# Combining four expert rows in a mixture-of-experts block: four scaled sums per tile, or one product and one reduction per group of tiles

## The chip, the core and the metric

The kernel runs on one core of a Trainium2 chip. The metric is the device time of one execution in microseconds (us), as the median of several runs; lower is better. The engines named below are TensorE (PE in the profile, its weight loads PEld), VectorE (DVE), ScalarE (ACT), GpSimd (POOL) and SyncE (SP). A row such as "SPq" is the queue on which an engine issues DMAs.

## The reference: what is computed

```python
x = x + layernorm(scan_block(layernorm(x)))         # first half, unchanged here
x = x + layernorm(moe(layernorm(x)))                # second half

def moe(x):                                         # T tokens, H = 128, E = 32 experts, K = 4
    scores = sigmoid(x @ gate_w.T)
    _, topk_ids = top_k(scores + e_bias, K)
    topk_w = take_along_axis(scores, topk_ids)
    topk_w = topk_w / sum(topk_w)                   # four weights per token
    a = silu(x @ w1[e]) * (x @ w3[e])               # for each chosen expert e
    out = sum over the four chosen e of topk_w[e] * (a @ w2[e])
    return out
```

The input is 16 x 256 x 128 float32, so 4096 tokens of 128 channels: 32 tiles of 128 tokens. The change touches only the last sum, the weighted one over a token's four experts.

## The kernel before

**Tiles, groups, halves.** The 32 tiles are worked on in groups of `GT` = 4 tiles; there are `G` = 8 groups, and two halves of 4 groups each. Every engine runs a program of its own; semaphores join them. Nothing is reordered by a scheduler: the order on each engine is the order of the code.

**Scatter, experts, gather.** After the scan block, each group's tokens get their four experts and weights (`wt_all`). POOL then writes each tile's rows four times into a DRAM buffer sorted by expert (`xs`, line 305, 128 indirect DMAs), one DMA per tile and choice. The experts' loop (lines 385 to 415, 667 to 700, 838 to 885) reads blocks of that buffer, runs the three matrix products and stores the results to a second buffer (`ys`). When a half's results are stored, POOL gathers them back (line 316): for each group, for each choice k, for each tile, one indirect DMA brings 128 rows of 128 floats into `yk`. These too are 128 DMAs, 16 per group. In the last group each k has a semaphore of its own (`s_last[k]`), in the others one semaphore counts all 16 (`s_yk[g]`).

**The finish.** Lines 419 to 451 (ACT) and 706 to 751 (DVE) do, group by group:

1. `first_choice(g)` on ACT: four ACTIVATEs, one per tile, write `yk[k=0] * weight` to one of three buffers (`mix`, `xn`, `hn`, by g modulo 3).
2. `combine(g)` on DVE: for k = 1, 2, 3 and each of four tiles one SCALAR_TENSOR_TENSOR adds `yk[k] * weight` to it: twelve instructions of 128 x 128.
3. Layer norm: DVE's statistics (lines 456, 461), a square root on ACT (line 449), reciprocal and shift on DVE (lines 708, 712), the scaling `norm_last` on ACT (line 440), the residual sum `add_last` on DVE (line 717), the store by SP (line 255).

The steps of two groups are interlaced: `inverse(g - 1)` and `shift_last(g - 1)` stand in `combine(g)` behind k = 1 and k = 2, and `add_last(g - 1)` behind the statistics of group g. DVE and ACT reach the finish only after both halves of the experts' loop, since each engine's program is serial. POOL runs no arithmetic in it; it issues gathers.

Of the kernel before, what the change touches and what calls it, by code (L numbers as in the profile page):

```python
# [5 lines left out]
ALU = mybir.AluOpType  # L6
ACT = mybir.ActivationFunctionType
AX_X = mybir.AxisListType.X
# [5 lines left out]
P = 128  # L14
EPS = 1e-5
K = 4
GT = 4
# [6 lines left out]
def sandwich_kernel(nc: bass.Bass, x, Wi, bi, Wr, br, cap, gate_w, w1, w3, w2, e_bias, out, xs, ys):  # L24
    B, T, C = x.shape
    E, _, I = w1.shape
    TILES = B * T // P
    G = TILES // GT
    GH = G // HALVES
    TH = TILES // HALVES  # L30
# [11 lines left out]
    with ExitStack() as ctx:  # L42
        def sb(name, shape, dt=F32):
            return ctx.enter_context(nc.sbuf_tensor(name, shape, dt))

        def sem(name):
            return ctx.enter_context(nc.semaphore(name))
# [26 lines left out]
        th_all, wt_all = sb("th_all", [P, TILES, E]), sb("wt_all", [P, TILES, K])  # L74
# [36 lines left out]
        yk = [sb(f"yk{h}", [P, TH, K, C]) for h in range(HALVES)]  # L111
        mix = [sb("mix", [P, GT, C]), xn, hn]
# [26 lines left out]
        v_weigh, v_wt = sem("v_weigh"), sem("v_wt")  # L139
# [8 lines left out]
        s_yk, s_last = [sem(f"s_yk{g}") for g in range(G - 1)], [sem(f"s_last{k}") for k in range(K)]  # L148
        l_mix, a_first, c_ve, c_std, c_rstd, c_shift, a_last, c_fin = (sem(n) for n in (
            "l_mix", "a_first", "c_ve", "c_std", "c_rstd", "c_shift", "a_last", "c_fin"))  # L150
# [171 lines left out]
        def _(act):  # L322
# [98 lines left out]
            def first_choice(g):  # L421

                h, b = int(g >= GH), g % 3
                act.wait_ge(v_wt, g + 1)
                if g >= 3:
                    act.wait_ge(c_fin, g - 2)
                if g == G - 1:
                    act.wait_ge(s_last[0], 16 * GT)
                else:
                    act.wait_ge(s_yk[g], 16 * GT * K)  # L430
                for j in range(GT):
                    t = g * GT + j
                    ins = act.activation(mix[b][:, j, :], yk[h][:, t - h * TH, 0, :], ACT.Identity, scale=wt_all[:, t, 0:1])  # L433
                ins.then_inc(a_first, 1)

            def norm_last(g):
                b = g % 3
                act.wait_ge(c_shift, g + 1)
                for j in range(GT):
                    ins = act.activation(mix[b][:, j, :], mix[b][:, j, :], ACT.Identity,  # L440
                                         bias=shift3[:, g % 2, j:j + 1], scale=rstd3[:, g % 2, j:j + 1])
                ins.then_inc(a_last, 1)

            for g in range(G):
                first_choice(g)
                if g:
                    norm_last(g - 1)
                act.wait_ge(c_ve, g + 1)
                act.activation(std3[:, g % 2, :], mv3[:, g % 2, :, 1], ACT.Sqrt, bias=eps_c[:]).then_inc(c_std, 1)
# [3 lines left out]
        def _(dve):  # L453
            def bn(source, st):
                for j in range(GT):
                    ins = dve.bn_stats(st[:, j, :], source(j))  # L456
                return ins

            def aggregate(st, mv):
                for j in range(GT):  # L460
                    ins = dve.bn_aggr(mv[:, j, :], st[:, j, :])
                return ins
# [243 lines left out]
            def inverse(g):  # L706
                dve.wait_ge(c_std, g + 1)
                dve.reciprocal(rstd3[:, g % 2, :], std3[:, g % 2, :]).then_inc(c_rstd, 1)

            def shift_last(g):  # L710
                dve.wait_ge(c_rstd, g + 1)
                dve.scalar_tensor_tensor(out=shift3[:, g % 2, :], in0=mv3[:, g % 2, :, 0], scalar=-1.0,
                                         in1=rstd3[:, g % 2, :], op0=ALU.mult, op1=ALU.mult).then_inc(c_shift, 1)

            def add_last(g):
                dve.wait_ge(a_last, g + 1)
                dve.tensor_tensor(x_sb[:, g * GT:(g + 1) * GT, :], mix[g % 3][:], x_sb[:, g * GT:(g + 1) * GT, :],
                                  ALU.add).then_inc(c_fin, 1)

            def combine(g, h):  # L720

                b = g % 3
                dve.wait_ge(a_first, g + 1)
                for k in range(1, K):
                    if g == G - 1:
                        dve.wait_ge(s_last[k], 16 * GT)
                    if k > 1:
                        dve.wait_ge(l_mix, g * K + k - 1)
                    for j in range(GT):
                        t = g * GT + j  # L730
                        ins = dve.scalar_tensor_tensor(out=mix[b][:, j, :], in0=yk[h][:, t - h * TH, k, :],  # L731
                                                       scalar=wt_all[:, t, k:k + 1], in1=mix[b][:, j, :],
                                                       op0=ALU.mult, op1=ALU.add)
                    ins.then_inc(l_mix, 1)
                    if k == 1 and g:
                        inverse(g - 1)
                    if k == 2 and g:
                        shift_last(g - 1)
                dve.wait_ge(l_mix, g * K + K - 1)
                bn(lambda j: mix[b][:, j, :], st3).then_inc(l_mix, 1)  # L740
                if g:
                    add_last(g - 1)
                dve.wait_ge(l_mix, g * K + K)
                aggregate(st3, mv3[:, g % 2, :, :]).then_inc(c_ve, 1)

            for g in range(G):
                combine(g, int(g >= GH))
# [178 lines left out]
```

## Time and profile before

| | us |
|---|---|
| median of 3 runs | 389.22 |
| lowest, highest | 388.41, 390.21 |
| profiled execution | 389.71 |
| its span, first to last instruction | 387.8 |
| POOL busy | 253.9 (65%) |
| DVE busy | 219.6 (57%) |
| ACT busy | 200.8 (52%) |
| PE busy | 199.7 (51%) |

The profile shows one execution. Times within it are counted from the first instruction. "Busy" counts instructions alone; an engine can be short of busy because it waits for another one ("<-DVE ..." names which) or because it has a fixed gap ahead of each instruction in which it waits for nothing the profile shows ("<-issue"). So an engine with 65% busy can still be the one that never rests.

### The profile page before, as it was taken

How to read it: one execution, taken by the hardware profiler on the slowest of the kernel's cores; microseconds unless marked ns; L12 is line 12 of the kernel's file. 1: busy time of each engine (PE TensorE's matmuls, PEld its weight loads, DVE VectorE, ACT ScalarE, POOL GpSimd, SP SyncE). 2: the span in 40 equal slices, each digit the busy share in tenths (PEclk: the TensorE clock that was granted, in tenths of full speed). 3: DMA queues.
4: the chain of work that ended last, by engine and by line, in shares of the span. 5: the costliest groups of instructions: out<-in, count | busy, mean ns of one | idle time of the engine just before them, and what ended most of it. 6: DMA issues, size and time to landing. Idle time of an engine off the chain costs nothing.

```text
span 387.8 us, 6157 instructions
## 1 busy us (share of the span) xinstructions
PE 199.7 (51%) x1309; PEld 169.6 (44%) x1310; DVE 219.6 (57%) x961; ACT 200.8 (52%) x493; POOL 253.9 (65%) x292
## 2 busy tenths in 40 slices
PE   1546347436634469999995289999980000000000
PEld 0124225314523359989984179999870000000000
DVE  3256777876787625788543027887446865050524
ACT  6877887797765236656652046666544442020412
POOL 3000077777777777777777777777777777777770
PEclk9995666566565559999999579999996555555555
DMA  4999996111111146777764358888853333222211
GB/s 124 322 298 288 284 305 172 47 55 49 54 49 47 56 143 173 207 221 209 218 185 140 94 136 216 216 223 225 220 147 78 79 101 83 52 76 54 80 50 59
DMA packets 86074, 56.59 MB, mean 146 GB/s; under 512 B 8960, under 2 KB 81952, under 8 KB 86048
## 3 DMA queue, kind: packets, MB, share of 16 engines
q1 hardware_dynamic: 56096, 29.01, 27.1%
q0 software_dynamic: 8192, 16.79, 15.6%
q10 hardware_dynamic: 21760, 10.49, 9.3%
q8 instruction: 10, 0.16, 0.2%
q14 instruction: 16, 0.13, 0.1%
HBM read 25.86 MB, written 30.41 MB: 145 GB/s over the span
## 4 chain that ended last, share of the span: by engine, by line
POOL 48%; PE 19%; issue 18%; ACT 6%; DMA 4%; DVE 3%; SPq 1%; POOLq 1%; ACTq 0%; DVEq 0%
POOL xs_dram L305 32%; POOL yk L316 16%; PE bank L862 7%; PE bank L879 4%; PE bank L871 2%; PE bank L857 2%; ACT xn L326 1%; DMA xb<-xs_dram 1%; PE bank L791 1%; DMA x_sb<-in_L_attn_x_dram 1%; ACT hn L326 1%; DMA yk<-ys_dram,row_ys 1%; DMA ys_dram<-yb 1%; ACT L339 1%; DMA xs_dram<-xn_all,row_xs 1%
## 5 line engine op out<-in xcount | busy, mean ns | idle before, releaser
L305 POOL DMA_INDIRECT xs_dram<-xn_all,row_xs x128 | 127.1, 993 | 83.5 <-DVE row_xs L566 44.8
L316 POOL DMA_INDIRECT yk<-ys_dram,row_ys x128 | 123.4, 964 | 39.0 <-issue 38.7
L862 PE MATMUL bank<-w,xbT 128*128 x320 | 69.2, 341 | 0.4 <-ACT xbT L399 0.4
L677 DVE TENSOR_TENSOR act_a<-silu,bank 128x192 f32<-128x192 f32 x80 | 28.4, 355 | 60.7 <-ACT silu L402 57.1
L862 PEld LDWEIGHTS bank<-w,xbT 128*128 128x128 f32 x320 | 53.0, 200 | 1.1 <-issue 0.8
L399 ACT COPY xbT<-bank 128x256 f32<-128x256 f32 x80 | 29.7, 373 | 40.6 <-PE bank L857 40.1
L879 PE MATMUL bank<-w2s,aT 96*128 x320 | 49.6, 277 | 0.1
L879 PEld LDWEIGHTS bank<-w2s,aT 96*128 96x128 f32 x320 | 42.0, 191 | 1.4 <-issue 1.2
L857 PE MATMUL bank<-ident,xb 128*128 128x128 f32 x160 | 34.0, 291 | 14.8 <-DMA xb<-xs_dram 13.3
L402 ACT ACTIVATE silu<-bank 128x192 f32<-128x192 f32 x80 | 26.5, 331 | 26.5 <-PE bank L862 25.8
L682 DVE COPY yb<-bank 128x256 f32<-128x256 f32 x80 | 34.0, 425 | 5.7 <-PE bank L879 4.7
L871 PE MATMUL bank<-ident,act_a 128*96 128x128 f32 x160 | 31.3, 278 | 1.6 <-issue 1.3
L406 ACT COPY aT<-bank 96x256 f32<-96x256 f32 x80 | 28.9, 361 | 3.2 <-PE bank L871 2.3
L857 PEld LDWEIGHTS bank<-ident,xb 128*128 128x128 f32 x160 | 21.2, 149 | 17.4 <-DMA xb<-xs_dram 15.5
L771 PE MATMUL bank<-base,ones 128*128 128x32 f16 x32 | 4.1, 193 | 36.3 <-DVE mask L531 36.3
L871 PEld LDWEIGHTS bank<-ident,act_a 128*96 128x96 f32 x160 | 20.0, 129 | 6.2 <-issue 2.8
L791 PE MATMUL bank<-ident,xn 128*128 128x128 f32 x32 | 8.9, 433 | 24.0 <-ACT xn L326 24.0
L771 PEld LDWEIGHTS bank<-base,ones 128*128 128x128 f16 x32 | 3.1, 104 | 41.5 <-DVE mask L531 41.5
L731 DVE SCALAR_TENSOR_TENSOR mix<-yk,wt_all,mix 128x128 f32<-128x128 f32 x36 | 10.3, 347 | 18.4 <-ACT mix L433 18.3
L731 DVE SCALAR_TENSOR_TENSOR xn<-yk,wt_all,xn 128x128 f32<-128x128 f32 x36 | 10.3, 348 | 14.4 <-DMA yk<-ys_dram,row_ys 11.0
L791 PEld LDWEIGHTS bank<-ident,xn 128*128 128x128 f32 x32 | 5.7, 217 | 27.1 <-ACT xn L326 27.1
L456 DVE BATCH_NORM_STATS2 st<-x_sb 128x6 f32<-128x128 f32 x64 | 13.9, 280 | 4.6 <-DMA x_sb<-in_L_attn_x_dram 4.6
(163 smaller groups left out, 396.5 us busy)
## 6 DMA issues: line engine op xcount, KB each, us to landing
xb<-xs_dram SPq DMA_DIRECT2D x160, 64.0 KB
ys_dram<-yb ACTq DMA_DIRECT2D x80, 128.0 KB
xs_dram<-zeros SPq DMA_DIRECT2D x2, 2048.0 KB, 13.5
ys_dram<-zeros SPq DMA_DIRECT2D x2, 2048.0 KB, 11.8
x_sb<-in_L_attn_x_dram SPq DMA_DIRECT2D x8, 256.0 KB, 5.4
xs_dram<-xn_all,row_xs POOLq DMA_INDIRECT x128, 2.3
yk<-ys_dram,row_ys POOLq DMA_INDIRECT x128, 2.5
out_dram<-x_sb SPq DMA_DIRECT2D x8, 256.0 KB, 2.3
```

The source lines that it names most:

```text
L305: pool.indirect_dma_start(out=xs[h], out_offset=bass.IndirectOffsetOnAxis(ap=row_xs[:, j, k:k + 1], axis=0), in_=xn2_all[:, j, :], in_offs ...
L316: pool.indirect_dma_start(out=yk[h][:, j - h * TH, k, :], out_offset=None, in_=ys[h], in_offset=bass.IndirectOffsetOnAxis(ap=row_ys[:, j, ...
L399: act.copy(xbT[:, p, :, :].rearrange("c b t -> c (b t)"), ps_xbT[p][:, 0:2 * P]).then_inc(b_xc[h], 1)
L402: act.activation(silu[:, o, :, :], ps_gu[o][:, 0:4 * I].rearrange("t (b w i) -> t b w i", b=2, w=2)[:, :, 0, :], ACT.Silu).then_inc(b_silu ...
L406: act.copy(aT[:, p, :, :].rearrange("i b t -> i (b t)"), ps_aT[p][0:I, 0:2 * P]).then_inc(b_aTc[h], 1)
L677: dve.tensor_tensor(act_a[:, o, :, :], silu[:, o, :, :], ps_gu[o][:, 0:4 * I].rearrange("t (b w i) -> t b w i", b=2, w=2)[:, :, 1, :], ALU ...
L682: dve.tensor_copy(yb[:, (i + 1) % BODY, :, :].rearrange("t b c -> t (b c)"), ps_y[o][:, 0:2 * P]).then_inc(b_yc[h], 1)
L731: ins = dve.scalar_tensor_tensor(out=mix[b][:, j, :], in0=yk[h][:, t - h * TH, k, :], scalar=wt_all[:, t, k:k + 1], in1=mix[b][:, j, :], o ...
L857: ins = pe.transpose(ps_xbT[p][:, b * P:(b + 1) * P], xb[:, 2 * i + b, :], ident[:])
L862: ins = pe.matmul(ps_gu[o][:, b * 2 * I:(b + 1) * 2 * I], xbT[:, o, b, :], w13[:, bass.ds(expert(i - 1, b), 1), :, :].rearrange("c a w i - ...
L871: ins = pe.transpose(ps_aT[p][0:I, b * P:(b + 1) * P], act_a[:, p, b, :], ident[:])
L879: ins = pe.matmul(ps_y[o][:, b * P:(b + 1) * P], aT[:, o, b, :], w2s[:, bass.ds(expert(i - 3, b), 1), :].rearrange("i a c -> i (a c)"), st ...
```

## The change

For groups 0 to 6 `first_choice` is no longer called. `combine(g)` now waits itself for the group's gathers and its weights. One TENSOR_TENSOR over all four tiles and all four choices (128 x 2048) multiplies `yk` in place by the weights, broadcast over the 128 channels. `inverse(g - 1)` and `shift_last(g - 1)` follow. One TENSOR_REDUCE then adds the four choices, reading `yk` with the choice as the innermost index (a step of 128 floats) and writing 128 x 512. The statistics and the rest stay. The last group, g = 7, keeps its old form: `first_choice` on ACT and twelve SCALAR_TENSOR_TENSORs.

```diff
             for g in range(G):
-                first_choice(g)
+                if g == G - 1:
+                    first_choice(g)
                 if g:
                     norm_last(g - 1)
...
             def combine(g, h):
 
                 b = g % 3
-                dve.wait_ge(a_first, g + 1)
+                rows = yk[h][:, g * GT - h * TH:(g + 1) * GT - h * TH, :, :]
+                if g < G - 1:
+
+                    dve.wait_ge(v_wt, g + 1)
+                    dve.wait_ge(s_yk[g], 16 * GT * K)
+                    dve.tensor_tensor(rows, rows, wt_all[:, g * GT:(g + 1) * GT, :].unsqueeze(3).to_broadcast([P, GT, K, C]),
+                                      ALU.mult).then_inc(l_mix, 1)
+                    if g:
+                        inverse(g - 1)
+                        shift_last(g - 1)
+                    dve.wait_ge(l_mix, g * K + 1)
+                    dve.tensor_reduce(mix[b][:], rows.rearrange("p j k c -> p j c k"), AX_X, ALU.add).then_inc(l_mix, K - 2)
+                else:
+                    dve.wait_ge(a_first, 1)
                 for k in range(1, K):
-                    if g == G - 1:
-                        dve.wait_ge(s_last[k], 16 * GT)
+                    if g < G - 1:
+                        continue
+                    dve.wait_ge(s_last[k], 16 * GT)
                     if k > 1:
                         dve.wait_ge(l_mix, g * K + k - 1)
```

DVE's program for group 5, before (`hn` is this group's buffer, `xn` that of group 4, x3 means three more of the same, "waits" names semaphores):

```order
L731 SCALAR_TENSOR_TENSOR hn<-yk1,wt_all,hn 128x128 [waits a_first]
L731 SCALAR_TENSOR_TENSOR hn<-yk1,wt_all,hn 128x128 x3
L708 RECIPROCAL rstd3<-std3 128x4 [waits c_std]
L731 SCALAR_TENSOR_TENSOR hn<-yk1,wt_all,hn 128x128 [waits l_mix]
L731 SCALAR_TENSOR_TENSOR hn<-yk1,wt_all,hn 128x128 x3
L712 SCALAR_TENSOR_TENSOR shift3<-mv3,rstd3 128x4 [waits c_rstd]
L456 BN_STATS st3<-hn 128x6 [waits l_mix]
L717 TENSOR_TENSOR x_sb<-xn,x_sb 128x512 [waits a_last]
L461 BN_AGGR mv3<-st3 128x2 [waits l_mix]
```

The same place in the changed kernel:

```order
L725 TENSOR_TENSOR yk1<-yk1,wt_all 128x2048 [waits s_yk5,v_wt]
L705 RECIPROCAL rstd3<-std3 128x4 [waits c_std]
L709 SCALAR_TENSOR_TENSOR shift3<-mv3,rstd3 128x4 [waits c_rstd]
L731 TENSOR_REDUCE hn<-yk1 128x512 [waits l_mix]
L453 BN_STATS st3<-hn 128x6 [waits l_mix]
L714 TENSOR_TENSOR x_sb<-xn,x_sb 128x512 [waits a_last]
L458 BN_AGGR mv3<-st3 128x2 [waits l_mix]
```

DVE's first instruction of the group waits for the gathers (`s_yk5`) instead of for ACT (`a_first`), twelve instructions have become two, and both steps of group 4's norm stand between the product and the sum.

ACT's program around group 6, before:

```order
L449 ACTIVATE std3<-mv3,eps_c 128x4 [waits c_ve]
L433 ACTIVATE mix<-yk1,wt_all 128x128 [waits s_yk6,c_fin,v_wt]
L433 ACTIVATE mix<-yk1,wt_all 128x128 x3
L440 ACTIVATE hn<-hn,shift3,rstd3 128x128 [waits c_shift]
L440 ACTIVATE hn<-hn,shift3,rstd3 128x128 x3
```

and in the changed kernel:

```order
L446 ACTIVATE std3<-mv3,eps_c 128x4 [waits c_ve]
L436 ACTIVATE hn<-hn,shift3,rstd3 128x128 [waits c_shift]
L436 ACTIVATE hn<-hn,shift3,rstd3 128x128 x3
```

The four scaled copies and their wait for the gathers have left ACT's program; the order of what is left is the same.

## Rows read from the trace of the kernel before

**Rows 1.** The page: the chain that ended last, and POOL's two groups.

```profile
POOL 48%; PE 19%; issue 18%; ACT 6%; DMA 4%; DVE 3%; SPq 1%; POOLq 1%; ACTq 0%; DVEq 0%
...
L305 POOL DMA_INDIRECT xs_dram<-xn_all,row_xs x128 | 127.1, 993 | 83.5 <-DVE row_xs L566 44.8
L316 POOL DMA_INDIRECT yk<-ys_dram,row_ys x128 | 123.4, 964 | 39.0 <-issue 38.7
```

**Rows 2.** Lines of POOL, 292 to 388 us; then min/median/max of all gathers (ns).

```profile
L316 POOL DMA_INDIRECT yk<-ys_dram,row_ys x68 | 65.7, 967 | 20.7 <-issue 20.4 <-DMA ys_dram<-yb 0.3
...
L316 POOL DMA_INDIRECT yk<-ys_dram,row_ys x128: 943/947/1391, 215.3 to 376.4; - x128
```

**Rows 3.** Timeline (start us, duration us) of DVE and POOL: indirect DMAs that took longer.

```profile
244.07 0.68 DVE L624 TENSOR_TENSOR hot<-val_all,top_rows 128x512 f16<-128x512 f32 x1
244.21 1.36 POOL L316 DMA_INDIRECT yk<-ys_dram,row_ys  x1 [0.30 <-issue]
...
310.01 0.68 DVE L717 TENSOR_TENSOR x_sb<-xn,x_sb 128x512 f32<-128x512 f32 x1
310.31 1.20 POOL L316 DMA_INDIRECT yk<-ys_dram,row_ys  x1 [0.30 <-issue]
...
316.83 0.67 DVE L717 TENSOR_TENSOR x_sb<-hn,x_sb 128x512 f32<-128x512 f32 x1
316.94 1.39 POOL L316 DMA_INDIRECT yk<-ys_dram,row_ys  x1 [0.31 <-issue]
...
365.08 1.02 POOL L316 DMA_INDIRECT yk<-ys_dram,row_ys  x1 [0.30 <-issue]
```

**Rows 4.** Timeline: gathers beside a reduction and beside the scaled sums.

```profile
247.15 0.68 DVE L633 TENSOR_REDUCE wsel<-picked 128x16 f32<-128x512 f32 x1
247.41 0.95 POOL L316 DMA_INDIRECT yk<-ys_dram,row_ys  x1 [0.30 <-issue]
...
294.96 1.06 POOL L316 DMA_INDIRECT yk<-ys_dram,row_ys  x1 [0.31 <-issue]
```

**Rows 5.** Groups by line and shape (busy us, mean ns): rows that price the new instructions.

```profile
L508 DVE TENSOR_TENSOR x_sb<-x_sb,hn 128x512 f32<-128x512 f32 x8 | 5.6, 700 | 6.7 <-ACT hn L326 6.7
L633 DVE TENSOR_REDUCE wsel<-picked 128x16 f32<-128x512 f32 x8 | 5.4, 676 | 0.0
L557 DVE TENSOR_REDUCE add<-mask 128x32 f32<-128x128 f16 x8 | 2.9, 362 | 0.0
L555 DVE TENSOR_TENSOR val_all<-bank,mask 128x128 f32<-128x128 f32 x8 | 2.3, 284 | 0.8 <-PE bank L776 0.8
L717 DVE TENSOR_TENSOR x_sb<-mix,x_sb 128x512 f32<-128x512 f32 x3 | 2.0, 673 | 0.0
```

**Rows 6.** Timeline: DVE's last copy of the experts' loop, and POOL's next gather.

```profile
290.11 0.42 DVE L682 COPY yb<-bank 128x256 f32<-128x256 f32 x1 [0.35 <-PE bank L879]
...
291.20 0.94 POOL L316 DMA_INDIRECT yk<-ys_dram,row_ys  x1 [0.30 <-issue]
```

**Rows 7.** Timeline: group 5's last gather and ACT's start behind it.

```profile
336.25 0.95 POOL L316 DMA_INDIRECT yk<-ys_dram,row_ys  x1 [0.30 <-issue]
...
338.89 1.28 ACT L433 ACTIVATE hn<-yk,wt_all 128x128 f32<-128x128 f32 x4 [13.61 <-DMA yk<-ys_dram,row_ys]
```

**Rows 8.** Timeline: group 6's finish, the last gather, and the end.

```profile
358.99 1.28 ACT L433 ACTIVATE mix<-yk,wt_all 128x128 f32<-128x128 f32 x4 [13.18 <-DMA yk<-ys_dram,row_ys]
...
365.20 0.37 DVE L461 BATCH_NORM_AGGREGATE mv<-st 128x2 f32<-128x6 f32 x4
...
365.81 1.26 ACT L433 ACTIVATE xn<-yk,wt_all 128x128 f32<-128x128 f32 x4
...
369.12 1.14 DVE L731 SCALAR_TENSOR_TENSOR xn<-yk,wt_all,xn 128x128 f32<-128x128 f32 x4 [3.54 <-DMA yk<-ys_dram,row_ys]
...
376.43 0.95 POOL L316 DMA_INDIRECT yk<-ys_dram,row_ys  x1 [0.30 <-issue]
...
379.01 1.14 DVE L731 SCALAR_TENSOR_TENSOR xn<-yk,wt_all,xn 128x128 f32<-128x128 f32 x4 [3.88 <-DMA yk<-ys_dram,row_ys]
```

More of the change, by code:

```diff
@@ L424, in first_choice @@
                 act.wait_ge(v_wt, g + 1)
-                if g >= 3:
-                    act.wait_ge(c_fin, g - 2)
-                if g == G - 1:
-                    act.wait_ge(s_last[0], 16 * GT)
-                else:
-                    act.wait_ge(s_yk[g], 16 * GT * K)
+                act.wait_ge(c_fin, g - 2)
+                act.wait_ge(s_last[0], 16 * GT)
                 for j in range(GT):
@@ L722, in combine @@
                 b = g % 3
-                dve.wait_ge(a_first, g + 1)
+                rows = yk[h][:, g * GT - h * TH:(g + 1) * GT - h * TH, :, :]
[11 more added lines that the diff above has]
+                    dve.wait_ge(a_first, 1)
                 for k in range(1, K):
-                    if g == G - 1:
-                        dve.wait_ge(s_last[k], 16 * GT)
+                    if g < G - 1:
+                        continue
+                    dve.wait_ge(s_last[k], 16 * GT)
                     if k > 1:
```

## The prediction

> **What bounds the kernel now.** I read the chain of work that ended last first. POOL and "issue" hold 48% and 18% of it, and POOL's two groups of indirect DMAs stand behind that [rows 1]. The reader should see the idle column: of the 128 gathers' 39.0 us of idle time, 38.7 is "issue", a fixed 0.30 us ahead of each one. The scatters' idle time holds one real wait, 44.8 us at the start for the routing. From there to the last gather POOL never waits for data. A gather takes 0.947 us (the median) and 0.30 us of gap, so one starts every 1.25 us.
>
> Next the finish, from 292 us on. POOL runs 68 gathers there, of 967 ns on average [rows 2]. The last begins at 376.43 us, its data reach DVE at 379.01, and the rest is a tail of sums, norm and store [rows 8]. DVE and ACT sit and wait for gathers in between: ACT's copies for groups 5 and 6 come after idle times of 13.61 and 13.18 us [rows 7, 8]. So work taken off DVE or ACT in groups 0 to 6 shortens nothing, and whatever delays POOL by 1 us delays the end by 1 us.
>
> **Does DVE delay POOL? Yes, and the rows show how.** A few gathers take longer than 0.947 us. One started at 310.31 and took 1.20, that is 0.25 more; a product or sum of DVE with both inputs in SBUF ran from 310.01 to 310.69. Another started at 316.94 and took 0.44 more; DVE's ran from 316.83 to 317.50. A third, at 244.21, took 0.41 more, beside a TENSOR_TENSOR that reads a broadcast operand, from 244.07 to 244.75 [rows 3]. Take the delay off DVE's end and the gather's start: 310.69 - 0.25 - 310.31 = 0.13; 317.50 - 0.44 - 316.94 = 0.12; 244.75 - 0.41 - 244.21 = 0.13. One reading explains all three: each gather does something about 0.13 us after its start which cannot proceed while such an instruction runs, and goes on when that instruction ends, whatever its length. The gather at 365.08 with 0.07 more fits as well. A TENSOR_REDUCE, with one input, ran from 247.15 to 247.83 across the critical moment of the gather at 247.41 (247.54), which took 0.95: no delay [rows 4].
>
> The Trainium skill's page "SBUF — State Buffer", section "Who interferes with whom", says that a DVE instruction with two SBUF inputs contends with a GpSimd instruction that reads SBUF, that whichever came later blocks fully, and that a reduction never contends. By that rule, the trace agrees: the delays end with DVE's instruction.
>
> **The change, part by part.** Durations are the profiled execution's (389.71 us, 0.49 above the median).
>
> 1. *Removed from ACT:* 4 scaled copies in each of 7 groups, 1.28 us a group [rows 7, 8]. ACT's wait for gathers hid all of it. Worth 0.
>
> 2. *Removed from DVE:* 12 scaled sums a group, 3 x 1.14 us [rows 8]. Hidden too, but they delayed POOL. The 68 gathers lost 68 x (967 - 947) ns = 1.4 us [rows 2]. The sums of line 717 caused 0.25 + 0.44 + 0.07 [rows 3], together 0.8. The other 0.6 lies in five gathers like the one at 294.96, each with some 0.12 more [rows 4]. A short instruction of 0.27 us pitch can only hold a gather briefly. Gain: 0.6 us.
>
> 3. *Added, the product, 128 x 2048, seven times.* From 128 to 512 elements a row an instruction grows from 284 to 673 ns [rows 5], 1.01 ns an element; 1536 more give 0.673 + 1.56 = 2.23; from the 700 ns row, (700 - 284) / 384 = 1.08 ns gives 2.36. I take 2.28 us. This is longer than POOL's pitch of 1.25 us, so each product must catch a gather's critical moment. If that comes p after the product's start (p between 0 and 1.25), POOL stands still for 2.28 - p: between 1.03 and 2.28 us, 1.65 on average for an arbitrary phase. Once held, POOL resumes at the product's end, so each product costs one such stall and not two.
>    - Group 0: DVE is free at 290.53 and its rows have long landed, so the product starts near 290.6. The next critical moment is 291.20 + 0.13 = 291.33 [rows 6]. Stall 290.6 + 2.28 - 291.33 = 1.55.
>    - Groups 1 to 3 start as soon as DVE is through the group before, in a phase that hangs on the reduction's length. 3 x 1.65 = 4.95.
>    - Groups 4 to 6 start when their last gather has landed, so in step with POOL. ACT's copy started 338.89 - 336.25 = 2.64 after the last gather's start; DVE's last wait took 379.01 - 376.43 = 2.58. The second gather behind it has its critical moment 2 x 1.25 + 0.13 = 2.63 after that start [rows 7, 8]. That is a tie: a start just before it costs 2.58 + 2.28 - 2.63 = 2.23, one just behind it 2.64 + 2.28 - 3.88 = 1.04. I take the middle, 1.65 each: 4.95.
>    Sum 1.55 + 4.95 + 4.95 = 11.4 us.
>
> 4. *Added, the reduction to 128 x 512, seven times.* Nearest rows: 676 ns for 512 elements, so 0.676 + 1536 x 1.0 ns = 2.2 us; and the one reduction that reads with a step and adds fours, 362 ns for 128, 78 more than a plain instruction of that size [rows 5], scaled sixteenfold 1.25 more, 3.5 us. It has one input, so it holds no gather. What it costs is DVE time. I take 2.3; both ends matter for phases alone. The skill's same page has a note on cache lines of 16 bytes (section "Door 1: The DMA port swizzle"): a step beyond one line pays a penalty. By it the longer end is the one to expect; the sum stays, since DVE has room.
>
>    *The room:* before, group 6 took from 358.99 (ACT's copy) to 365.57 (statistics), 6.6 us. Of this 1.28 + 3 x 1.14 = 4.7 were copy and scaled sums, 1.9 the rest. Now product 2.28, reduction 2.3 and the rest, say 2.0 since the small steps of the norm find fewer gaps: 6.6; with 3.5, 7.8. Behind it ACT copies group 7's first choice, which ended at 367.07, while DVE waited until 369.12: 2.0 us of slack [rows 8], and the product's stall moves that landing by 1 to 2 us more. Groups 0 to 3 would take 4 x 7.8 at most, to 322; group 4 landed 16 x 1.25 = 20 us ahead of group 5, near 319 [rows 7], and lands later by the stalls of groups 0 to 3, near 325.
>
> 5. *The sums of line 717* stay, but meet POOL in another phase. Six lie before the last gather. A sum of 0.675 us catches a moment with probability 0.675 / 1.25 = 0.54, and then holds it 0.34 us on average: 6 x 0.18 = 1.1, against 0.8 before: +0.3. Should each catch one for 0.27, as the reduction of 2.3 would place them, it is +0.8; none, -0.8.
>
> 6. *The last group* and everything ahead of 290 us: unchanged, 0. The wait moved to DVE has nothing queued behind it but this finish. ACT's table load moves to the front of the finish, where ACT waits for statistics anyway.
>
> Total: -0.6 + 11.4 + 0.3 = +11.1, 400.8 for the profiled execution and 400.3 for the median. I round to **400.5 us**, 2.9% slower.
>
> **Rivals.**
>
> *The stall is capped or partial.* The largest delay in rows 3 is 0.44 us, and no row shows a longer instruction than 0.68 holding POOL. If a long instruction let POOL in between its rows, a product would cost some 0.5: 7 x 0.5 - 0.6 = +2.9, 392.1. Against it: delays end with the instruction to 0.01 us in every row. Chance 0.08.
>
> *No stall at all* (the other side: not slower). If an in-place product with broadcast weights took its second input another way than the instructions in rows 3, only the gains would be left: -0.6, and -0.8 should the sums no longer meet a gather: 387.8 to 388.6. The same page of the Trainium skill also tells of a probe in which `tensor_tensor` did not stall a GpSimd DMA. As a mechanism here it would mean that gathers go on at 1.25 us beside the product; rows 3 speak against it, since one row there has a broadcast operand. It decides if the product holds POOL under 0.1 us. Chance 0.07, 0.01 of it for a gain beyond 0.5% (1.9 us), which is about what a measurement can tell from no change.
>
> *The reduction is so slow that DVE bounds.* It would take over 2.3 + 2.0 + 1 = 5.3 us before group 7 notices; at 7 us it adds 1.7 to the forecast, 402.2. Chance 0.02.
>
> *The forecast,* 0.83. Its own bounds: every product at 1.03 and no sum catching, 7.2 - 0.6 - 0.8 = +5.8, 395.0; every product at 2.28 and +0.8, 16.0 + 0.2 = +16.2, 405.4.
>
> **How the numbers follow.** The range 395 to 405 is the forecast's own, with about 0.81 of the chance (0.83 less its extreme ends, plus the slow reduction). Faster by over 0.5%: 0.01. Within 0.5%: 0.06. Slower: 0.93, the forecast, the capped stall and the slow reduction.
>
> **What would show it.** The changed profile should have a product of 2.2 to 2.4 us, and beside each of the seven one gather of 2.0 to 3.2 us; the mean of the last 68 gathers should rise from 967 to about 1130 ns (967 + 11.1 us / 68); the last gather should start near 387.5, and the time behind it should stay (2.6 us to its landing, then the same tail). The reduction should hold no gather. I am wrong if gathers beside the product stay at 0.95, if two gathers are held by one product, or if the time behind the last gather grows.

## The result, and the profile after

The changed kernel takes 396.84 us (median of 10 runs, 395.98 to 398.47) where the kernel before took 389.16 (10 runs): a ratio of 1.0211, 95% interval 1.019 to 1.0231. It is slower by 7.7 us. The profiled execution took 397.57 us with a span of 395.7, against 389.71 and 387.8.

The page of the changed kernel (group rows: line, engine, operation, count, then busy us, mean ns, idle us before and who ended it):

```profile
PE 34%; POOL 18%; ACT 17%; issue 13%; DVE 8%; DMA 5%; SPq 4%; POOLq 0%; ACTq 0%; DVEq 0%
...
L305 POOL DMA_INDIRECT xs_dram<-xn_all,row_xs x128 | 126.2, 986 | 83.4 <-DVE row_xs L563 44.6
L316 POOL DMA_INDIRECT yk<-ys_dram,row_ys x128 | 132.2, 1033 | 39.0 <-issue 39.0
...
L725 DVE TENSOR_TENSOR yk<-yk,wt_all 128x2048 f32<-128x2048 f32 x7 | 15.9, 2277 | 30.5 <-DMA yk<-ys_dram,row_ys 30.5
```

Beside [rows 1], the gathers' busy time has grown from 123.4 to 132.2 us, 8.8 us, and their idle time is 39.0 us as before, now all of it "issue". That is the whole difference: the scatters took 0.9 us less and began 0.15 us earlier (the code there is the same), so 7.8 is left, and the last gather starts at 384.26 where it started at 376.43 [rows 8]. The chain's shares look quite different from before, with 34% on PE, but not because PE became the bound. The chain follows what released each step. In one kernel it stays on POOL through the experts' loop, in the other it steps from a gather to the store that had just landed, and so into PE's work. POOL's idle column settles it: in the gathers it waited for nothing but its fixed gap.

Where the 8.8 us lie, in the timeline of DVE and POOL (start us, duration us), for groups 0, 2, 5 and 6:

```profile
288.53 2.28 DVE L725 TENSOR_TENSOR yk<-yk,wt_all 128x2048 f32<-128x2048 f32 x1
289.13 2.50 POOL L316 DMA_INDIRECT yk<-ys_dram,row_ys  x1 [0.30 <-issue]
...
302.69 0.68 DVE L714 TENSOR_TENSOR x_sb<-mix,x_sb 128x512 f32<-128x512 f32 x1
302.90 1.28 POOL L316 DMA_INDIRECT yk<-ys_dram,row_ys  x1 [0.30 <-issue]
303.56 2.26 DVE L725 TENSOR_TENSOR yk<-yk,wt_all 128x2048 f32<-128x2048 f32 x1
304.49 2.15 POOL L316 DMA_INDIRECT yk<-ys_dram,row_ys  x1 [0.30 <-issue]
...
344.10 0.94 POOL L316 DMA_INDIRECT yk<-ys_dram,row_ys  x1 [0.30 <-issue]
344.18 2.29 DVE L725 TENSOR_TENSOR yk<-yk,wt_all 128x2048 f32<-128x2048 f32 x1 [13.40 <-DMA yk<-ys_dram,row_ys]
345.34 1.95 POOL L316 DMA_INDIRECT yk<-ys_dram,row_ys  x1 [0.30 <-issue]
...
365.52 2.29 DVE L725 TENSOR_TENSOR yk<-yk,wt_all 128x2048 f32<-128x2048 f32 x1 [13.42 <-DMA yk<-ys_dram,row_ys]
366.67 1.97 POOL L316 DMA_INDIRECT yk<-ys_dram,row_ys  x1 [0.30 <-issue]
```

Beside each product one gather, and only one, takes 1.92 to 2.50 us in place of 0.95. Each time its start + 0.13 + its delay is the product's end: 289.13 + 0.13 + 1.55 = 290.81. The seven delays are 1.55, 0.97, 1.20, 1.21, 1.22, 1.00 and 1.02, together 8.2 us. Besides these, each of the six residual sums (line 714) now holds one gather for 0.32 to 0.34 us, 2.0 us together. Those of before came to 0.8 [rows 3], the scaled sums to 0.6. So 8.2 + 2.0 - 1.4 = 8.8.

The tail is as before; compare [rows 8]:

```profile
384.26 0.94 POOL L316 DMA_INDIRECT yk<-ys_dram,row_ys  x1 [0.30 <-issue]
386.87 1.14 DVE L742 SCALAR_TENSOR_TENSOR xn<-yk,wt_all,xn 128x128 f32<-128x128 f32 x4 [3.86 <-DMA yk<-ys_dram,row_ys]
```

2.61 us from the last gather to its sums, where it was 2.58. DVE's and ACT's shorter or longer work in between did not reach the end.

### The profile page after: what moved, and what is told of

Same layout as the page of the kernel before. It is cut to its first block, busy times and chain, and to the rows that moved or that the text cites. A ratio compares the mean times of both kernels' runs of the same rounds, so it can differ in the third digit from the quotient of the medians.

```text
span 395.7 us, 6066 instructions
## 1 busy us (share of the span) xinstructions
PE 196.1 (50%) x1309; PEld 167.5 (42%) x1310; DVE 237.3 (60%) x891; ACT 192.1 (49%) x465; POOL 261.9 (66%) x292
## 4 chain that ended last, share of the span: by engine, by line
PE 34%; POOL 18%; ACT 17%; issue 13%; DVE 8%; DMA 5%; SPq 4%; POOLq 0%; ACTq 0%; DVEq 0%
POOL yk L316 18%; PE bank L873 12%; PE bank L890 8%; PE bank L882 4%; PE bank L868 4%; ACT hn L326 3%; ACT xn L326 3%; SPq L230 2%; PE bank L802 2%; DMA xb<-xs_dram 2%; ACT at L351 1%; PE bank L814 1%; ACT L357 1%; PE bank L808 1%; ACT ti L353 1%
## 5 line engine op out<-in xcount | busy, mean ns | idle before, releaser
L316 POOL DMA_INDIRECT yk<-ys_dram,row_ys x128 | 132.2, 1033 | 39.0 <-issue 39.0
L725 DVE TENSOR_TENSOR yk<-yk,wt_all 128x2048 f32<-128x2048 f32 x7 | 15.9, 2277 | 30.5 <-DMA yk<-ys_dram,row_ys 30.5
L446 ACT ACTIVATE std<-mv,eps_c 128x4 f32<-128x4 f32 x8 | 2.4, 297 | 32.7 <-DVE mv L458 32.7
```

Source lines behind the costliest of these rows:

```text
L316: pool.indirect_dma_start(out=yk[h][:, j - h * TH, k, :], out_offset=None, in_=ys[h], in_offset=bass.IndirectOffsetOnAxis(ap=row_ys[:, j, ...
```

## The experiments

The theory: a DVE instruction with two SBUF inputs stops a gather at a fixed moment, 0.13 us after its start, and lets it go when the instruction ends. The rivals: any long DVE work beside a gather does it; or DVE's own time in the finish is what counts, since the reduction takes 3.6 us. All changes below are shown against the changed kernel unless said otherwise.

### Weights in PSUM

```diff
+            wt_ps = bank[5][:, 0:TILES * K].rearrange("p (t k) -> p t k", k=K)
...
-                    dve.tensor_tensor(rows, rows, wt_all[:, g * GT:(g + 1) * GT, :].unsqueeze(3).to_broadcast([P, GT, K, C]),
+                    dve.tensor_tensor(rows, rows, wt_ps[:, g * GT:(g + 1) * GT, :].unsqueeze(3).to_broadcast([P, GT, K, C]),
...
+            dve.tensor_copy(bank[5][:, 0:TILES * K], wt_all[:].rearrange("p t k -> p (t k)")).then_inc(v_wp, 1)
```

> The changed kernel, but DVE first copies the weights to a PSUM bank, and each of the seven products reads them from there, so it has one SBUF input instead of two; same shape, same place, same reduction. Theory (a DVE instruction with two SBUF inputs holds a gather until it ends): no gather beside a product is held, 8.2 us of delay goes, 396.8 - 8.2 = 388.6 us; the sums of line 717 still hold six gathers for about 0.33 us each. Rival 1 (any long DVE instruction, or its traffic on SBUF, holds POOL): unchanged, 396.8. Rival 2 (the finish's work on DVE is what lengthens the run, since the reduction takes 3.6 us): unchanged, 396.8, or 0.3 more for the copy.

387.97 us; ratio to the kernel before 0.9978 (0.9957 to 0.9999). Its timeline, group 5's product and then a residual sum:

```profile
336.33 2.29 DVE L728 TENSOR_TENSOR yk<-yk,bank 128x2048 f32<-128x2048 f32 x1 [9.67 <-DMA yk<-ys_dram,row_ys]
337.47 0.94 POOL L317 DMA_INDIRECT yk<-ys_dram,row_ys  x1 [0.30 <-issue]
...
343.29 0.67 DVE L715 TENSOR_TENSOR x_sb<-xn,x_sb 128x512 f32<-128x512 f32 x1
343.73 1.05 POOL L317 DMA_INDIRECT yk<-ys_dram,row_ys  x1 [0.30 <-issue]
```

The product is as long as it was, 2.29 us, and the gather whose critical moment (337.60) lies in it takes 0.94. Nothing changed but where one operand lies (and one copy of 128x128 ahead of the finish), and 8.9 us went. Both rivals fall. The residual sum, whose two inputs are in SBUF still, goes on holding: four of the six did, for 0.8 us in all in place of 2.0, since the phases have moved. So 8.2 + 1.2 = 9.4 us less delay, against 8.9 measured; the forecast of 388.6 had left the sums' 1.2 out.

### The product in four pieces

```diff
-                    dve.tensor_tensor(rows, rows, wt_all[:, g * GT:(g + 1) * GT, :].unsqueeze(3).to_broadcast([P, GT, K, C]),
-                                      ALU.mult).then_inc(l_mix, 1)
+                    for j in range(GT):
+                        ins = dve.tensor_tensor(rows[:, j], rows[:, j], wt_all[:, g * GT + j, :].unsqueeze(2).to_broadcast([P, K, C]),
+                                                ALU.mult)
+                    ins.then_inc(l_mix, 1)
```

> The changed kernel with each product written as four instructions of 128 x 512, one per tile, all with two SBUF inputs. Theory (held until the instruction ends): a critical moment comes every 1.25 us, two fall into the 2.4 us of the four pieces, and each waits for the end of its piece, 0.3 us on average: 7 x 0.6 = 4.2 us in place of 8.2, 392.8 us; gathers beside the products take 1.0 to 1.5 us and none 2. Rival (DVE's time or traffic): the same work and slightly more DVE time, 396.8 to 397.2.

390.61 us, ratio 1.0034 (1.0006 to 1.0061): 6.2 us below the changed kernel at the same two SBUF inputs and slightly more DVE time. Groups 0, 3, 4 and 5:

```profile
288.63 2.54 DVE L726 TENSOR_TENSOR yk<-yk,wt_all 128x512 f32<-128x512 f32 x4
289.20 0.94 POOL L316 DMA_INDIRECT yk<-ys_dram,row_ys  x1 [0.30 <-issue]
290.45 0.95 POOL L316 DMA_INDIRECT yk<-ys_dram,row_ys  x1 [0.31 <-issue]
...
312.30 2.46 DVE L726 TENSOR_TENSOR yk<-yk,wt_all 128x512 f32<-128x512 f32 x4
313.21 2.37 POOL L316 DMA_INDIRECT yk<-ys_dram,row_ys  x1 [0.30 <-issue]
...
320.31 2.46 DVE L726 TENSOR_TENSOR yk<-yk,wt_all 128x512 f32<-128x512 f32 x4
321.22 1.16 POOL L316 DMA_INDIRECT yk<-ys_dram,row_ys  x1 [0.30 <-issue]
...
339.35 2.50 DVE L726 TENSOR_TENSOR yk<-yk,wt_all 128x512 f32<-128x512 f32 x4 [10.97 <-DMA yk<-ys_dram,row_ys]
340.45 1.01 POOL L316 DMA_INDIRECT yk<-ys_dram,row_ys  x1 [0.30 <-issue]
```

Three of the seven groups delayed a gather visibly, by 1.42, 0.21 and 0.06 us. The expectation, 0.6 a group, was too high, because it let the critical moments fall anywhere. They do not. A piece begins every 0.61 us, and two of these, 1.22, are nearly POOL's 1.25. The pieces of group 0 begin at 288.63, 289.23, 289.85 and 290.45; the moments, 289.33 and 290.58, come 0.10 and 0.13 us behind a beginning, and both gathers go on as if nothing ran. Groups 1 and 2 show the same. So an instruction holds a gather only if it began some 0.1 us or more before the moment, and a good part of the gain here is a lucky phase.

The expectation also missed one thing. At 313.21 the gather's moment fell half way through the second piece, and it was held to the end of the last one (314.76), across the seams between the pieces. At 321.22 the moment fell at the same place in the second piece, and the gather went on at its end, 321.56, as it did at 340.45. So a seam may let POOL in and need not; what decides is open.

### Two and three idle copies ahead of the product, groups 4 to 6

The diff is that of two copies; the second run has `[:3]`.

```diff
+                    if g >= GH:
+                        for d in (3, 6, 7)[:2]:
+                            dve.tensor_copy(bank[d][:, 0:4 * I], bank[2][:, 0:4 * I])
                     dve.tensor_tensor(rows, rows, wt_all[:, g * GT:(g + 1) * GT, :].unsqueeze(3).to_broadcast([P, GT, K, C]),
```

> The changed kernel with two idle copies from PSUM to PSUM of 128 x 384 (about 1.0 us together) ahead of the product in groups 4, 5 and 6; their results are not used. Theory (phase): the same gather is caught earlier in the product, so each of the three delays grows from 1.0 to 1.2 us to about 2.1, +2.9 us, 399.7; if one group's product starts just behind the critical moment it is spared, +1.8, 398.6. Rival (DVE's path in the finish bounds): only group 6's start counts, +1.0, 397.8. Rival (DVE has room and phases don't matter): 396.8.

> As the run before with three idle copies (about 1.45 us together). Theory (phase): the product now misses the gather it caught and holds the next one, 1.1 to 1.4 us each: +0.5 us against the changed kernel, 397.3, so less than with two copies though DVE starts later. Rival (DVE's path bounds): +1.5, 398.3, more than with two copies.

399.93 us with two (ratio 1.0284, 1.0241 to 1.0328), 397.0 with three (1.0197, 1.0153 to 1.024). Group 5 with two copies:

```profile
344.57 1.03 DVE L727 COPY bank<-bank 128x384 f32<-128x384 f32 x2 [13.43 <-DMA yk<-ys_dram,row_ys]
345.51 2.28 DVE L728 TENSOR_TENSOR yk<-yk,wt_all 128x2048 f32<-128x2048 f32 x1
345.69 2.92 POOL L316 DMA_INDIRECT yk<-ys_dram,row_ys  x1 [0.30 <-issue]
```

and with three:

```profile
343.50 1.49 DVE L727 COPY bank<-bank 128x384 f32<-128x384 f32 x3 [12.13 <-DMA yk<-ys_dram,row_ys]
344.69 0.94 POOL L316 DMA_INDIRECT yk<-ys_dram,row_ys  x1 [0.30 <-issue]
344.90 2.28 DVE L728 TENSOR_TENSOR yk<-yk,wt_all 128x2048 f32<-128x2048 f32 x1
345.94 2.07 POOL L316 DMA_INDIRECT yk<-ys_dram,row_ys  x1 [0.30 <-issue]
```

With two, the product starts 0.31 us ahead of the gather's critical moment (345.82) and holds it 1.97 us. With three, that gather's moment (344.82) passes 0.08 us before the product starts; the next one is held for 1.12. More delay on DVE gave less time on the clock: 2.9 us less. Only the phase explains this, and a bound on DVE's path is excluded. The three delays sum to 5.8 us with two copies and 3.5 with three, against 3.2 in the changed kernel.

### Combined rows in PSUM, in the kernel before

Against the kernel before:

```diff
-        mix = [sb("mix", [P, GT, C]), xn, hn]
+        mix = [bank[i].rearrange("p (j c) -> p j c", j=GT) for i in (0, 1, 4)]
```

> The kernel before, unchanged but for the three buffers of the combined rows, which now are PSUM banks 0, 1 and 4 (idle in the finish): every scaled sum of DVE reads one SBUF tensor and one in PSUM, and so does the residual sum. Theory: no gather of the finish is held, 1.4 us less than the kernel before, 387.7 us. Rival (delays come with any DVE work beside a gather): unchanged, 389.1. If reading PSUM made the tail behind the last gather slower, that would take some of it back.

386.91 us, ratio 0.9952 (0.9938 to 0.9966): 2.3 us faster than the kernel before. Lines of POOL, 300 to 376 us:

```profile
L316 POOL DMA_INDIRECT yk<-ys_dram,row_ys x60 | 56.6, 944 | 18.3 <-issue 18.3
```

The mean is the undisturbed 944 ns; no gather is held. Beside the 967 ns of [rows 2] this is 1.6 us over 68 gathers (1.4 by the median that the forecast used). From the last gather's start to the end of the span it takes 384.6 - 373.48 = 11.1 us instead of 387.8 - 376.43 = 11.4, another 0.3. The rest lies ahead of the finish, in code that is the same. Part of it is the same kind of delay, by the luck of the phase: there, too, DVE runs 128x512 instructions with two SBUF inputs, which held three gathers for 0.8 us in the trace of before (one is the gather at 244.21 in [rows 3]) and two for 0.3 us in this one.

### Both in PSUM, in the changed kernel

The two edits above together.

> The changed kernel with both: weights read from PSUM by the product, combined rows in PSUM banks. Theory: against the run with the weights alone in PSUM (387.97, with 0.8 us of delay left from four residual sums) another 0.8 us less, 387.2 us; gathers of the finish all take 0.95 us. Rival (what is left of the sums' delay doesn't reach the end): 388.0.

387.32 us, ratio 0.9951 (0.9936 to 0.9966). Its gathers show the same mean of 944 ns. The last 0.8 us of holding is gone, as expected. The two PSUM versions can't be told apart: once nothing holds POOL, whether DVE combines by twelve sums or by product and reduction is worth nothing.

### The reduction with unit step

It adds four neighbouring floats, not the four choices, so what it computes is something else.

```diff
-                    dve.tensor_reduce(mix[b][:], rows.rearrange("p j k c -> p j c k"), AX_X, ALU.add).then_inc(l_mix, K - 2)
+                    dve.tensor_reduce(mix[b][:], rows.rearrange("p j k c -> p j (k c)").rearrange("p j (c k) -> p j c k", k=K), AX_X, ALU.add).then_inc(l_mix, K - 2)
```

> The changed kernel, but the reduction adds four neighbouring floats (unit step) instead of the four choices, so what it computes is another sum; output values differ, work on the other engines is the same. It prices the step: 2.3 us a reduction instead of 3.63 if the step is what costs, 3.6 if short groups of four do. Theory for the time: DVE's finish is up to 9 us shorter in all, but the products hold the same seven gathers for 1.0 to 1.5 us each, 396 to 397.5 us. Rival (DVE's time bounds the finish): 388 to 395.

397.44 us, ratio 1.0212 (1.0197 to 1.0228). Groups of the reduction, in this run and (second fence) in the changed kernel:

```profile
L731 DVE TENSOR_REDUCE mix<-yk 128x512 f32<-128x2048 f32 x3 | 6.9, 2285 | 0.1
```

```profile
L731 DVE TENSOR_REDUCE mix<-yk 128x512 f32<-128x2048 f32 x3 | 10.9, 3628 | 0.1
```

The step of 128 floats costs 1.34 us a reduction, 9.4 us over the seven. Taking these 9.4 us off DVE changed the time by nothing that can be measured. The products' delays still come to 8.7 us. One of them is 2.1 us: product and gather both began at 294.40, so the moment came 0.13 us behind the product's start, where the pieces had let it pass, and here the gather was held.

### A copy with one SBUF input

In the version with both in PSUM:

```diff
+                    if g >= GH:
+                        dve.tensor_copy(yk[0][:, 0:8, :, :].rearrange("p j k c -> p (j k c)"),
+                                        yk[0][:, 8:16, :, :].rearrange("p j k c -> p (j k c)"))
                     dve.tensor_tensor(rows, rows, wt_ps[:, g * GT:(g + 1) * GT, :].unsqueeze(3).to_broadcast([P, GT, K, C]),
```

> The version with weights and combined rows in PSUM (387.32), plus one SBUF to SBUF copy of 128 x 4096 ahead of the product in groups 4, 5 and 6; its result is not used. It has one input only, in SBUF. It asks whether one SBUF input is enough to be harmless. Theory A (only a second SBUF input holds a gather): gathers beside the copy take 0.95 us, 387.3 us. Theory B (the Trainium skill, page SBUF — State Buffer, section Who interferes with whom: a copy in a mode that uses both ports blocks GpSimd too): a gather beside each copy is held to the copy's end. The copy's length is open, 4.1 us at 1 ns an element, some 2.2 if the fast mode runs; in that case one hold of 0.9 to 1.2 us each, +3.2, 390.5 us; at 4.1 us about 3 us each, 396.

391.81 us, ratio 1.0077 (1.0046 to 1.0107), 4.5 us above the version without the copies (5.2 if each is taken against the kernel before as measured with it, 388.53 and 389.20). Group 5's copy:

```profile
338.05 2.47 POOL L317 DMA_INDIRECT yk<-ys_dram,row_ys  x1 [0.30 <-issue]
338.11 2.29 DVE L729 COPY yk<-yk 128x4096 f32<-128x4096 f32 x1 [8.89 <-DMA yk<-ys_dram,row_ys]
```

The copy runs at 0.56 ns an element, so in a faster mode than the product's 1.1, and holds a gather: theory B. But at another moment. 340.40 - 1.53 - 338.05 = 0.82: the gather is stopped some 0.82 us after its start, not 0.13, in all three groups, each for 1.50 to 1.54 us. That makes 4.6 us, where 3.2 were expected from the moment at 0.13. The product does not stop a gather at 0.82: in the changed kernel one began 0.08 us behind the gather at 344.10, in nearly the same phase as this copy, and that gather took 0.94; so did the gather at 344.69 with three idle copies, under a product from 344.90 on. Whether a fast copy stops one at 0.13 as well is not shown, since all three copies began only 0.06 to 0.07 us ahead of that moment, where the product lets it pass too. The copy also shows that the instruction that starts first need not win: the gather had started 0.06 us ahead of it and was the one held. So one SBUF input is not enough to be harmless. What sets the harmless product with weights in PSUM apart is that it neither reads a second SBUF input nor runs at the copy's rate.

## Why the prediction held, and where it was off

**What bounds the kernel.** POOL without a rest from the first scatter to the last gather. Confirmed by POOL's idle column, by the unit-step run (9.4 us off DVE, nothing gained) and by the idle copies (more DVE delay, less time).

**The mechanism.** A gather is stopped 0.13 us after its start until a DVE instruction with two SBUF inputs ends, however long it is, if that began at least some 0.1 us before. Confirmed for 2.28 us, more than three times the longest in [rows 3], and by taking the second input out of SBUF. The rival of a capped delay is dead with 1.55 us (and 1.97 with two idle copies); that of no delay too. The Trainium skill's page "SBUF — State Buffer", section "Who interferes with whom", has both halves: two SBUF inputs block a GpSimd instruction that reads SBUF, and a copy in a two-port mode blocks as well. The runs agree with both: 8.2 us of holding by the products, none by them with the weights in PSUM, and 1.50 to 1.54 us by each fast copy. By the recorded starts, though, it is not always the later one that waits: each gather held by a fast copy had started before it. The account on that page of a `tensor_tensor` that did not stall a GpSimd DMA does not hold for these indirect DMAs, which seven products held for 0.97 to 1.55 us.

**One delay per product.** Right, seven of seven.

**The sizes.** Forecast +11.1 us, measured +7.7: the mis-sized step is the seven products' delay, 11.4 us forecast, 8.2 measured. Hence the last gather began at 384.26 and not near 387.5, and the last 68 took 1071 ns on average and not 1130.
- Product 2.28 us: measured 2.277. Group 0: 1.55 forecast, 1.55 measured, though through a product and a gather that both started some 2 us earlier than in the trace of before; partly luck.
- Groups 4 to 6: I called it a tie and took the middle, 1.65 each. It fell on the late side three times: 1.22, 1.00, 1.02, close to the 1.04 worked out for that side. The rows show why. At 344.10 the gather's critical moment is 344.23, 0.05 us after the product's recorded start at 344.18, and yet it is not held. An instruction takes hold a little after the start the trace records, and the middle of two outcomes was no outcome at all. For the same reason my least delay of 1.03 was no bound: the moment can come 1.29 us into a product, and 0.97, 1.00 and 1.02 lie below it.
- Groups 1 to 3: forecast at an arbitrary phase, 1.65 each; measured 0.97, 1.20, 1.21. The phase isn't arbitrary. Group 0's product releases a gather at its end, 290.81; four gathers later there is a moment at 295.81, 0.04 us behind the start of group 1's product (295.77), too early to be held, and the next, 297.06, waits 0.97 us. The two runs with idle copies, which leave these groups as they are, have 0.97 there as well. In groups 2 and 3 the residual sum sets the phase. It holds a gather, which therefore goes on exactly when the sum ends (303.37). The next critical moment follows 1.25 us later (304.62), while the product starts 0.19 us behind the sum's end (303.56); that leaves 2.26 - 1.06 = 1.20 of delay. The same value, 1.21, came out with the unit-step reduction, though that is 1.34 us shorter.

**The residual sums.** Forecast +0.3, measured 2.0 - 0.8 = +1.2. The average over random phases was wrong for the same reason, and the case that I had put beside it, each sum catching one (+0.8), was the one that came. The product releases a gather at its own end, and the sum then follows at a fixed distance. So all six catch one, for 0.33 us with the long reduction, 0.24 with the short one.

**The scaled sums, -0.6:** as forecast. **The reduction:** I took 2.3 us between ends of 2.2 and 3.5; it took 3.63, the long end and a little more, which is where the note on cache lines in the Trainium skill ("SBUF — State Buffer", section "Door 1: The DMA port swizzle") pointed. It cost nothing on the path, as argued. **ACT and the tail:** 0, as forecast. The last 0.9 to 1.1 us between +8.8 in the gathers and +7.7 came from the scatters and the start, in code that is the same.

## What to carry to other kernels

Before adding DVE work beside an engine that issues indirect DMAs without rest, ask what that work takes from it, not whether DVE has time: a long instruction with two SBUF inputs, or a fast SBUF copy, stops it until it ends. Moving one operand to an idle PSUM bank took the delay away at no cost, and made even the kernel before 0.5% faster. Cutting the long instruction into four took most of it away, but partly by luck of the phase. When one engine's release sets the phase of the other, don't average over phases: follow the pattern for one period.

## What the runs showed that I had not expected

- A gather can be stopped at two moments: 0.13 us after its start by an instruction with a second SBUF input, which does nothing to it at 0.82, and 0.82 us after it by a fast copy (delays of 1.50 to 1.54 us, three of three).
- Four back-to-back pieces of 0.6 us held one gather for 1.42 us across their seams, others only to the end of a piece, and not at all a gather whose moment came up to 0.13 us behind the beginning of a piece.
- A reduction that reads with a step of 128 floats takes 3.63 us for 2048 elements, with unit step 2.29.
